# Each weight half's preparation spread over two tile steps

**Profile.** One profiled execution on the slowest core, in us unless ns is written; L12 is line 12 of the kernel. 1 busy time (PEld: TensorE's weight loads), 2 busy tenths in 40 slices (PEclk: granted clock), 3 DMA queues, 4 the chain that ended last, 5 costly groups with the idle time before them and its releaser, 6 DMA issues. The chain is left out here.

```text
span 886.7 us, 21286 instructions
## 1 busy us (share of the span) xinstructions
PE 700.3 (79%) x5784; PEld 597.0 (67%) x5785; DVE 510.6 (58%) x1263; ACT 439.8 (50%) x740; POOL 296.3 (33%) x429
## 2 busy tenths in 40 slices
PE   5676598967509999999999586049999999999951
PEld 4555487857408787778888364038878888888840
DVE  4899846555464667776455377516764444444418
ACT  5888615414316777775544032138774444555410
POOL 4555211444441234443222125603442222222210
PEclk9989899879659999999999755569999999999985
DMA  9766155345135344432211412544422222122426
GB/s 271 224 210 212 24 162 158 87 149 172 59 110 135 92 142 137 115 115 49 47 47 38 179 61 76 182 128 130 122 67 49 52 55 47 47 49 52 138 73 237
DMA packets 107381, 99.75 MB, mean 112 GB/s; under 512 B 67009, under 2 KB 93058, under 8 KB 105090
## 3 DMA queue, kind: packets, MB, share of 16 engines
q1 hardware_dynamic: 97618, 75.45, 30.0%
q0 software_dynamic: 7296, 19.97, 6.2%
q10 hardware_dynamic: 2416, 3.70, 1.5%
HBM read 60.25 MB, written 30.47 MB: 102 GB/s over the span
## 5 line engine op out<-in xcount | busy, mean ns | idle before, releaser
L1021 ACT ACTIVATE U<-Z,tprm 128x256 f32<-128x256 f32 x352 | 177.2, 557 | 188.7 <-PE Z L1398 150.5
L1396 PE MATMUL Z<-xT,R 128*128 128x256 f16 x704 | 194.8, 277 | 43.9 <-DMA xT<-arena 40.9
L913 POOL DMA_INDIRECT ys<-yout,yid x88 | 108.3, 1230 | 326.4 <-DVE yout L1182 296.2
L1410 PE MATMUL Y<-R,U 128*128 x704 | 192.0, 273 | 16.5 <-DVE yout L1182 16.5
L1397 PE MATMUL Z<-xT,R 128*128 128x256 f16 x704 | 194.6, 276 | 0.0
L1398 PE MATMUL Z<-xT,R 128*128 128x256 f16 x704 | 194.5, 276 | 0.0
L1411 PE MATMUL Y<-R,U 128*128 x704 | 192.0, 273 | 0.0
L1412 PE MATMUL Y<-R,rows 128*128 x704 | 191.9, 273 | 0.0
L1203 DVE TENSOR_TENSOR rows<-U 128x512 f16<-128x512 f32 x176 | 121.9, 693 | 121.1 <-ACT U L1027 118.1
L1396 PEld LDWEIGHTS Z<-xT,R 128*128 x704 | 71.0, 101 | 58.0 <-issue 49.1
L1201 DVE CAST U<-U 128x512 f16<-128x512 f32 x88 | 39.3, 446 | 88.2 <-ACT U L1021 88.2
(11 more groups left out here) (225 smaller groups left out, 1106.6 us busy)
## 6 DMA issues: line engine op xcount, KB each, us to landing
stage<-in_L_ffn_W_dram SPq DMA_DIRECT2D x24, 1024.0 KB, 5.9
stage<-in_adj_dram SPq DMA_DIRECT2D x8, 1024.0 KB, 6.4
U<-in_adj_dram SPq DMA_DIRECT2D x8, 1024.0 KB, 5.3
R<-ys SPq DMA_DIRECT2D x16, 512.0 KB, 6.9
yout<-in_x_dram SPq DMA_DIRECT2D x32, 128.0 KB, 2.9
pad_rows<-zeros SPq DMA_DIRECT2D x8, 256.0 KB, 5.5
x_dram<-yout SPq DMA_DIRECT2D x16, 128.0 KB, 2.5
R<-x_dram SPq DMA_DIRECT2D x1, 2048.0 KB, 10.3
```

Of the source, the lines that this page charges most:

```text
L913: pool.indirect_dma_start(ys[l], bass.IndirectOffsetOnAxis(ap=yid[:, h, i:i + 1], axis=0), yout[:, h, i, :], None).then_inc(y_sent[h], 16)
L1021: act.activation(hid[:, c, :], Z[:, c, :], ACT.Relu, bias=tprm[:, h, 2 + c:3 + c], scale=tprm[:, h, 0:1]).then_inc(hid_made, 1)
L1396: pe.matmul(Z[:, c, :], hi, xT[:, h, k, :], start=(k == 0), stop=False)
L1410: pe.matmul(Y[:, i, :], hid_hi[:, h, c, block], hi, start=(c == 0), stop=False)
```

**Old kernel.**

| what | before |
|---|---|
| time, median of 3 runs (lowest to highest) | 882.27 us (881.7 to 884.43) |
| the profiled execution's own time | 888.55 us |
| its span | 886.7 us |
| TensorE busy | 700.3 us (79%) |
| VectorE busy | 510.6 us (58%) |
| ScalarE busy | 439.8 us (50%) |
| GpSimd busy | 296.3 us (33%) |
| TensorE's mean granted clock | 0.883 |

**Reference program.**

```python
x = x + a_norm(adj) @ layernorm(x) @ W.T + b           # x is 2048x256, adj 2048x2048
h0 = moe_level(layernorm(x), Wr0, W1_0, b1_0, W2_0, b2_0, 2)     # 4 experts
x = x + moe_level(h0, Wr1, W1_1, b1_1, W2_1, b2_1, 2)            # 8 experts

def moe_level(x, Wr, W1, b1, W2, b2, k):
    probs = softmax(x @ Wr);  pick the k best experts of each row
    h = relu(x_e @ W1[e] + b1[e])                      # 256 -> 1024
    y = h @ W2[e] + b2[e]                              # 1024 -> 256
    return sum over all experts of y * probs           # x_e is 0 where e was not picked
```

**Patch.**

`turn` still names the half that a step loads and squares; a new argument, `ended`, names the half squared in the step before, whose sum, scale, high and low parts are now made. On ScalarE the high part goes behind quarter 1 (it was behind quarter 2) and the square behind quarter 3 (it was behind quarter 0). On TensorE the sum goes behind quarter 0 of the next step (it was behind quarter 2 of the same). On VectorE the scale goes to the head of the step and the low part behind quarter 1 (it was behind the tile's result). The waits for finished weights and parameters are moved to match.

```diff
 in_tiles:
-            for t in range(2):
-                step(t, t % 2, (first, t % 2) if l else None)
-            turns = (first + 1, EM) if l else (0, EARLY)
-            with eng.Fori(*turns) as j:
+            at_first = 0 if l else 2
+            for t in range(at_first):
+                step(t, t % 2, None, None)
+            step(at_first, 0, (first, 0), None)
+            step(at_first + 1, 1, (first, 1), (first, 0))
+            with eng.Fori(first + 1, EM if l else EARLY) as j:
                 for o in range(2):
-                    step(j * 2 + (o + 2 - 2 * turns[0]), o, (j, o))
+                    step(j * 2 + (o + at_first - 2 * first), o, (j, o), (j, 0) if o else (j - 1, 1))
+            last = EM if l else EARLY
+            t_end = at_first + 2 * (last - first)
+            step(t_end, 0, None, (last - 1, 1))
+            step(t_end + 1, 1, None, None)
...
 gpsimd, step:
-                    if l == 1 and not isinstance(t, int):
-                        pool.wait_ge(params_made, 2 + turn[0] - EARLY if turn else 2 + EM - EARLY) if h or not turn else None
+                    if l == 1:
+                        if turn and h and not isinstance(t, int):
+                            pool.wait_ge(params_made, 2 + turn[0] - EARLY)
+                        elif not turn:
+                            pool.wait_ge(params_made, 2 + EM - EARLY)
 scalar, step:
-                        if turn and q == 0:
+                        if ended and q == 1:
+                            w_high(act, *turn_tiles(ended[0]), ms=(ended[1],))
+                        if turn and q == 3:
                             w_square(act, *turn_tiles(turn[0]), ms=(turn[1],))
-                        if turn and q == 2:
-                            w_high(act, *turn_tiles(turn[0]), ms=(turn[1],))
 vector, step:
+                    if ended:
+                        w_scale(dve, "tiles", *turn_tiles(ended[0]), ms=(ended[1],))
+                        if l == 1 and ended[1] == 1:
+                            level_params_dve(dve, 1, ended[0], 1)
                     for q in range(4):
...
-                        if turn and q == 1:
-                            w_scale(dve, "tiles", *turn_tiles(turn[0]), ms=(turn[1],))
+                        if ended and q == 1:
+                            w_low(dve, *turn_tiles(ended[0]), ms=(ended[1],))
                     if not (isinstance(t, int) and t == 0):
                         result(l, t - 1, 1 - h)
-                    if turn:
-                        if l == 1 and turn[1] == 1:
-                            level_params_dve(dve, 1, turn[0], 1)
-                        w_low(dve, *turn_tiles(turn[0]), ms=(turn[1],))
 tensor, step:
-                    if l == 1 and h and not isinstance(t, int):
-                        pe.wait_ge(w_lo, 2 * (EXPERTS[0] + (turn[0] if turn else EM)))
+                    if l == 1 and h and turn and not isinstance(t, int):
+                        pe.wait_ge(w_lo, 2 * (EXPERTS[0] + turn[0]))
+                    if l == 1 and h and not turn:
+                        pe.wait_ge(w_lo, 2 * (EXPERTS[0] + EM))
...
-                        if turn and q == 2:
-                            w_sum(pe, "tiles", *turn_tiles(turn[0]), ms=(turn[1],))
+                        if ended and q == 0:
+                            w_sum(pe, "tiles", *turn_tiles(ended[0]), ms=(ended[1],))
```

More of the change, by code:

```diff
@@ L718, in in_tiles @@
             first = EARLY if l else 0
-            for t in range(2):
-                step(t, t % 2, (first, t % 2) if l else None)
-            turns = (first + 1, EM) if l else (0, EARLY)
-            with eng.Fori(*turns) as j:
-                for o in range(2):
-                    step(j * 2 + (o + 2 - 2 * turns[0]), o, (j, o))
-            with eng.Fori(1 + turns[1] - turns[0], NT // 2 - 1) as i:
+            at_first = 0 if l else 2
[4 more added lines that the diff above has]
+            with eng.Fori(first + 1, EM if l else EARLY) as j:
+                for o in range(2):
+                    step(j * 2 + (o + at_first - 2 * first), o, (j, o), (j, 0) if o else (j - 1, 1))
[3 more added lines that the diff above has]
+            step(t_end + 1, 1, None, None)
+            with eng.Fori(t_end // 2 + 1, NT // 2 - 1) as i:
                 for o in range(2):
-                    step(i * 2 + o, o, None)
+                    step(i * 2 + o, o, None, None)
             for t in range(NT - 2, NT):
-                step(t, t % 2, None)
+                step(t, t % 2, None, None)
         block = ctx.enter_context(nc.Block())
@@ L802, in tiles, with step @@
                     sp.dma_start(CB[CW * b + E:CW * b + 2 * E, :], b2[l]).then_inc(cb_loaded, 16)
-                def step(t, h, turn):
+                def step(t, h, turn, ended):
                     if turn:
```

**Effect.** New time over old: 0.9757, so faster.

| what | before | after |
|---|---|---|
| time, median of 4 runs | 882.25 us (881.7 to 884.43) | 862.38 us (861.45 to 863.94) |
| ratio, with its 95% interval | | 0.9757 (0.9736 to 0.9778) |
| span of the profiled execution | 886.7 us | 859.7 us |

A forecast was written before the change was run, and what follows sets the result against it. TensorE at full clock was taken to bound the tile steps. From 882.3 us the 16.4 us wait for the scaled result was subtracted and about 1 us left over added, giving 867 us, range 862 to 874.

The forecast's parts named there:

- the mechanism: In preparing steps, the chain closed within one step holds ScalarE idle 2.48 us before the high part, making VectorE's result late.
- TensorE sets the pace: In the tile steps TensorE bounds at full clock: about 10.4 us a step without preparation, 11.7 us with it.
- all of the loss lies in one wait, for the scaled result: A tile's first layer-2 matmul waits for VectorE's scaled result: 10.8 us first level, 5.6 us second, over sixteen preparing steps.
- 16.4 us go and about 1 us comes back: Nearly all of TensorE's 16.4 us wait for the scaled result goes, with about 1 us left in total.
- the sum, 882.3 - 16.4 + 1: Time before, less the wait for the scaled result, plus what is left of it: 867 us.
- The low part behind the result was said to push the next step's start: On VectorE, the 2.35 us low part behind the tile's result pushes the next step's start further.
- That ScalarE and VectorE still fit: At 10.4 to 10.6 us a step both still fit, ScalarE with about 1.5 us to spare, VectorE less.
- "about a microsecond": The square ends about a microsecond before TensorE wants the sum behind the next quarter 0.
- The way to slower: High part about 2.5 us late, TensorE stands 1.5 us before the sum in sixteen steps: about 890 us; slower 0.03.

**Why the mechanism held and the sum came out short.**

The main cause of the 19.9 us is that ScalarE no longer waits inside a step for the scale of a half that it squared in the same step. Before, it stood 21.8 us for that in the first level's ten preparing steps; the relu of the last quarter came late, the result came late, and TensorE stopped ahead of the accumulator, 11.3 us in the first level and 5.2 in the second. With the square in one step and sum, scale and high part in the next, ScalarE's wait is 1.0 us and all stops that the preparation made are gone.

- TensorE sets the pace, and all of the loss lies in one wait, for the scaled result: the wait was the right one but not all. It was predicted that 16.4 us go and about 1 us comes back. The stops that the preparation made, measured from the starts of the matmuls, held 16.5 us together (15.5 in a second trace of the kernel before); all went, and nothing came back. That 16.4 comes close is luck, two errors that nearly cancel. The profile counts fifteen such waits (eleven and four), not one in each of the sixteen preparing steps, and two of these, 1.2 us each, stand at the ends of the levels, have nothing to do with the preparation and are still there. And each stop costs 0.16 us more than the wait says: the wait is counted from the end of a matmul that lasts 0.27 us, while the next could have started 0.11 us after its start.
- The step that failed is the sum, 882.3 - 16.4 + 1: it has no term outside that wait, and its 1 us for what comes back measured nothing. Two terms were missing. The gaps between the last matmul of a step and the first of the next fell from 2.1 to 1.3 us in the first level and from 3.5 to 2.1 in the second, 2.1 us together. In the first level they stand where TensorE's loop over the steps goes to its next turn, and the change rewrote the loops, with fewer turns: with the new loops but square, sum, scale and high part still in one step they were 1.3 us there too. Why a turn in the second level's steps without preparation also costs less, about 0.28 us instead of 0.39, stays open. And at the second level's start TensorE stood 4.2 us (3.0 in the second trace) ahead of the first sum, now 2.3 us: 0.7 to 1.9 us. No run gives the cause of that one: with the level's first weight load issued ahead of its first tile the stand shrank, but the tile came later and the time stayed at 884.16 us against 884.22.
- With the stops that makes 20.5 us by one trace of the kernel before and 18.3 by the other, where the forecast had 15.4; the medians differ by 19.9 us, and the ratio gives 21.4 (19.6 to 23.3). The traces themselves differ by some 2 and 4 us more, for matmuls at half clock in the second level, which start 0.21 us apart instead of 0.11. These are not counted as the change's: of four traces with the old order in that level two had a stretch at half clock behind the first sum, of four with the new order also two.
- The low part behind the result was said to push the next step's start: this step was wrong. With the low part alone moved into the next step, and the rest left in one step, the kernel took 884.58 us against 884.22, with ScalarE's wait in the first level at 21.0 us and TensorE's at 10.9 (21.8 and 10.8 before).
- But the place of the low part isn't free once the chain spans two steps, and the prediction had no word on that. With the low part put back behind the result, and all else as changed, the kernel took 873.55 us: half of the gain was lost, nearly all of it in the first level (226.8 us of tile steps where the changed kernel has 216.4). VectorE then makes the next scale behind the low part, and ScalarE stood 14.9 us for it. The low part also frees the staging buffer, the next weight load waits for it, and the coming tile's load waits behind that one; TensorE stopped 9.1 us at the heads of seven steps of the first level. With the tile's load issued first it took 875.02 us, ScalarE stood 17.6 us for the scale, and the stops stood ahead of the sum. So the change needs both: the chain opened by a step, and the low part early in the second.
- That ScalarE and VectorE still fit: held. In 22 us with preparation ScalarE is busy 18.3 us and VectorE 17.2, and in the step looked at the sum comes 0.82 us behind the square's end ("about a microsecond" was forecast). The way to slower, a stop of 1.5 us ahead of each sum, didn't come, since the high part found its scale ready. With the low part last and the tile's load first it did come in the first level: seven such stops, 8.3 us, with a high part that stood for its scale and a weight load that came late.
- Where it came from: with the new order in the second level alone the kernel took 877.56 us against 884.22, 6.7 us; the traces give 12.3 us for the first level.

The Trainium skill, page "Perfetto Trace Analysis", section "Optimization Strategy", says that the same gap coming again and again can mean too few buffers. The traces agree for one of the two: ten stops of 0.8 to 1.5 us in the first level came from the order of work before the change, and seven of 1.0 to 2.2 us came from the staging buffer when the low part was put last. No run had more buffers. The same page, section "Tensor Engine Instruction (MATMUL, LD_WEIGHTS)", says that a matmul's end is estimated and not observed; the rows here fit that, with matmuls that are said to last 0.27 us and start every 0.11 us, so the 0.16 us by which a stop exceeds its wait lies in the recorded end. No run here shows when a matmul really ends.

**What to carry to other kernels.**

Side work that passes over several engines in a ring (square, sum, scale, cast) should not be closed inside one step of a loop whose engines run in program order: put other work of the waiting engine between a hand-over and its use, and the waits can go without any work being saved. Here one quarter's work between square and sum was enough, with 0.82 us to spare. When such work is stretched over two steps, see what its last part releases: a buffer that comes free later holds up the load behind it, and whatever stands behind that load in its queue. And price a stop by the distance of the starts around it, not by the wait alone, and look at the first and last step of a loop, and at what each of its turns costs, by themselves.

**What the runs showed of the hardware.**

GpSimd's scatter of results takes 0.97 us alone, but took 2.80 us when it began in the middle of VectorE's low part, which reads two tensors of on-chip memory. The kernel before:

```profile
321.72 0.97 POOL L913 DMA_INDIRECT ys<-yout,yid  x1 [7.47 <-DVE yout L1182]
322.60 2.35 DVE L373 SCALAR_TENSOR_TENSOR R<-stage,wscl,R 128x2048 f32 x1 [0.29 <-issue]
...
323.00 2.80 POOL L913 DMA_INDIRECT ys<-yout,yid  x1 [0.30 <-issue]
```

It ended at 325.80, 0.85 us behind the low part's end (324.95). So did twelve of the thirteen scatters of the kernel before that began during a low part (0.84 to 0.85 us); one took its 0.97 us all the same. In the kernel after no scatter falls on a low part: the longest is 1.51 us (2.80 before), and GpSimd is busy 268.5 us instead of 296.3. It isn't what the time came from: with the low part alone moved only two scatters met one (1.95 and 2.28 us), and the time was the same, 884.58 us against 884.22. The Trainium skill, page "SBUF — State Buffer", section "Who interferes with whom", says that a VectorE instruction with two inputs there contends with a GpSimd instruction that reads it; twelve of the thirteen scatters, which take their indices from there, agree.

The granted clock fell to half (1.2 GHz) for 3.4 and 6.8 us in the second level's first steps in the two traces of the kernel before, at TensorE's stand ahead of the first sum. It also fell for 3.4 us with the new order in the second level alone (592.7 to 596.1 us, a stand of 2.4 us), and with the low part last and the tile's load first (a stand of 2.1 us). The trace of the changed kernel has no fall, with a stand of 2.1 us as well, nor has that with the low part alone moved, with a stand of 3.2 us. So it belongs to the execution as much as to the kernel, and is part of why the two profiled executions differ by more than the medians.
